# A graph network kernel: wide VectorE operands moved into PSUM, and nine wide products in the fourth loop

## The chip, the core and the metric

The kernel runs on one core of a Trainium2 chip. The time is device microseconds (us) from launch to the end of the program. The engines are TensorE (PE, its weight loads PEld), VectorE (DVE), ScalarE (ACT), GpSimd (POOL) and SyncE (SP). They run their own instruction streams and meet in semaphores. SBUF and PSUM have 128 partitions; PSUM has eight banks of 512 f32 columns.

## The reference

There are 12,500 nodes of 32 features and 400,000 edges, sorted by destination. Four layers run one after the other. Each takes `h = relu(layernorm(x))`, makes a message for every edge from the row of `h` at its source, sums the messages by destination, and adds the result to `x`:

```
L0: msg = h[src] * pattern                  ; x += mean over dst + h
L1: score = (Q[dst] . K[src]) * scale       ; softmax over dst ; x += h + (sum alpha V[src]) @ Wo
L2: msg = h[src]                            ; x += (sum over dst) @ W
L3: msg = sum over c of sh[c] * h[src] @ T_c, c = 0..8  ; x += sum over dst
```

## The kernel before, in words

The edges lie in four groups of 100,000. A chunk takes 800 consecutive edges of each group, so a layer has 125 chunks: 25 turns of a loop over a ring of `RING = 5` slots. In SBUF a chunk's gathered rows are `rows` (128 x 800: 25 columns j of 32 features, for 128 edges each). A transpose in 32 x 32 blocks, written with a step of 25 elements (`by_edge`), turns them so that a partition holds one feature of one group and the 800 edges lie along it in order. A scan along the edges (`keep * state + message`, where `keep` is 0 at a new destination) sums by destination; a second transpose turns the sums back and ScalarE's queue stores them.

The rows come in two ways. **POOL** gathers 25 minus `PE_COLS` columns of a chunk, one indirect DMA for each column (`rows<-h_table,idx`). **TensorE** makes the other columns ("tiles"): DVE compares keys with a target (`bit_hot<-keys,target`, L710), ACT casts the result to a one-hot matrix (`one_hot<-bit_hot`, L440), PE multiplies it in 14 matmuls with the table `h_parts` (L535) into a PSUM bank, and DVE masks (L731) and reduces (L737) the result into `rows`. Such a *pick* is L731, L710 (which makes the one-hot matrix for the tile `TILE_BUFS` further on) and L737. `PE_COLS` is 7, 7, 7, 7, 8 in layers 0 and 2, 4 in layer 1 and 2 in layer 3 of before. `TILE_BUFS[l]` banks and one-hot buffers stand in a ring. In front of a tile's matmuls PE waits for its one-hot matrix and for the pick of the tile that held the buffer:

```
pe.wait_ge(one_hot_cast, tile_at(one_hot_base, l, c, i + 1, ...))
pe.wait_ge(tile_used, tile_at(tile_base, l, c, i + 1 - TILE_BUFS[l], ...))
```

All orders are written out by hand. The tiles picked during chunk c are those of chunk c+1.

**Layer 1** (attention). DVE turns the rows (L955) and the queries (L957), scans the queries (L961), multiplies (`prod`, L962), does two picks, and waits for the scores; then it runs the maximum scan (L968), two subtractions (L971, L972), two more picks, and, once ACT has made two exponentials, a product, two scans, a scaled add and two transposes back. PE's loop body is: the four tiles of chunk c+1, then, after `prod` of chunk c, the score matmuls (L584). ACT copies the scores from PSUM to SBUF (L477).

**Layer 2** is picks, one transpose (L1045), one scan (L1024), one transpose back (L1027).

**Layer 3** works on halves of 400 edges: for each of nine coefficients c and two halves, PE spreads coefficient c over its group's partitions (`spread`, L602, into one of three banks), DVE multiplies with the rows (L1100), and PE multiplies with `bd_t` and adds into `acc` (`couple`, L609). A pick is done at two places of the 18 steps. At the chunk's end DVE splits the next chunk's coefficients into three bf16 parts (L1069 to L1073) and turns them (L1076), then scans and turns back the messages, which ACT has copied from `acc` (L510).

Of the kernel before, what the change touches and what calls it, by code (L numbers as in the profile page):

```python
# [43 lines left out]
D = 32  # L44
# [10 lines left out]
PE_COLS = ((7, 7, 7, 7, 8), (4,) * RING, (7, 7, 7, 7, 8), (2,) * RING)  # L55
PE_MAX = max(max(c) for c in PE_COLS)
BIT_BUFS = (3, 2, 3, 2)
TILE_BUFS = (3, 4, 4, 2)
# [3 lines left out]
HALF = CH // 2  # L62
# [4 lines left out]
def gnn_kernel(nc, x_in, src_c, src_pe, dst_c, dst_w, pattern_c, sh_c, wq, wk, wv, wo, w2, w3,  # L67
# [12 lines left out]
    assert all(len(set(PE_COLS[l])) == 1 and PE_COLS[l][0] % TILE_BUFS[l] == 0 for l in (1, 3))  # L80
# [6 lines left out]
    keep_rows = nc.dram_tensor("keep_rows", [NCH, G, CH], F32, kind="Internal").ap()  # L87
    sums = nc.dram_tensor("sums", [E, D], F32, kind="Internal").ap()
# [5 lines left out]
    with ExitStack() as ctx:  # L94
# [46 lines left out]
        sh_parts, shT = u[:, 0:CH // 2].bitcast(BF16), u[:, CH // 2:CH].bitcast(BF16)  # L141
        sh_rest = d[:, 0:J * SH].rearrange("p (j c) -> p j c", c=SH)
        rise = qT
# [43 lines left out]
        banks = [ctx.enter_context(nc.psum_tensor(f"bank{b}", [P, 512], F32)) for b in range(6)]  # L187
        bcast = banks[0:3]
        tile_banks = banks[3:6] + banks[0:2]
        node_ps = banks[5]  # L190
        acc = ctx.enter_context(nc.psum_tensor("acc", [P, 2, 512], F32))
# [14 lines left out]
        prod_ready, score_ready, score_copied, nb_ready = sem("prod_ready"), sem("score_ready"), sem("score_copied"), sem("nb_ready")  # L206
        decay_in, decay_ready, p_in, p_ready = sem("decay_in"), sem("decay_ready"), sem("p_in"), sem("p_ready")
        mx_ready, rise_ready, mz_m_ready = sem("mx_ready"), sem("rise_ready"), sem("mz_m_ready")
        shT_ready = sem("shT_ready")
        bcast_ready, weighted_ready, weighted_used = sems("bcast_ready", 3), sems("weighted_ready", 3), sems("weighted_used", 3)  # L210
        msg_copied = sem("msg_copied")
# [19 lines left out]
        def gathers(l, t, r):  # L231

            each = 16 * (J - PE_COLS[l][r])
            return t * each + (each + (16 * TURNS * (J - PE_COLS[l - 2][r]) if l >= 2 else 0))
# [36 lines left out]
        def _(sp):  # L271
# [36 lines left out]
            for l in range(LAYERS):  # L308
# [4 lines left out]
                if l == 1:  # L313
                    sp.wait_ge(keep_stored, 16 * NCH + START)
                load_keys(l, None, 0)
                load_keys(l, None, 1)
                with sp.Fori(0, TURNS) as t:
                    for r in range(RING):
# [98 lines left out]
        def _(act):  # L417
            for s in (*outs_stored, score_copied, msg_copied, keep_stored):
                act.sem_inc(s, START)
# [51 lines left out]
            with act.Fori(0, TURNS) as t:  # L471
                for r in range(RING):
# [3 lines left out]
                    act.wait_ge(score_ready, n)  # L476
                    nc.scalar.activation(s_sb.rearrange("p (a c) -> p a c", a=2), acc[:, :, 0:HALF], ACT.Copy).then_inc(score_copied, 1)  # L477
# [3 lines left out]
                    nc.scalar.activation(d, rise, ACT.Relu, scale=-1.0).then_inc(p_in, 1)  # L481
# [762 lines left out]
```

## Time and profile before

| | |
|---|---|
| median of three runs | 15134.62 us (15128.14 to 15138.26) |
| the profiled execution, its time | 15161.35 us |
| its span, first to last instruction | 15159.3 us |
| busy share: PE, DVE, ACT, POOL | 72%, 83%, 22%, 74% |
| layer 0, 1, 2, 3 loops (us from the start) | 95 to 3450, 3763 to 7575, 7790 to 10710, 10898 to 15000 |

Matmuls are pipelined, so a busy PE isn't a PE at its peak. "Granted clock" is TensorE's clock as a share of its higher level. Idle time is put down to what came last by the profile.

### The profile page before, as it was taken

The page shows a single profiled execution, that of the slowest core. Times are in us where ns is not written, and L with a number is a line of the kernel's source. Part 1 is how long each engine was busy: PE and PEld are TensorE (multiplying, and loading weights), DVE is VectorE, ACT ScalarE, POOL GpSimd, SP SyncE. Part 2 cuts the span into 40 slices and gives each one's busy share as a digit, 9 for nine tenths or more (in the row PEclk, how much of TensorE's full clock was granted, in tenths as well). Part 3 has the DMA queues.
Part 4 walks back from the last instruction along what each step waited for, and adds up shares of the span by engine and source line. Part 5 has one row for each costly group of instructions (what it writes and reads, how often), then busy time and mean ns, then how long its engine had stood idle before and what let it go on. Part 6 is the DMA issues. An engine that isn't in the chain of part 4 may idle for free.

```text
span 15159.3 us, 163549 instructions
## 1 busy us (share of the span) xinstructions
PE 10883.4 (72%) x46407; PEld 8608.1 (57%) x46407; DVE 12546.4 (83%) x15779; ACT 3296.9 (22%) x3678; POOL 11252.0 (74%) x10446
## 2 busy tenths in 40 slices
PE   7888888882555555555559999999477777777774
PEld 6777777772444444444458888888344444444442
DVE  9999999994888888888878888888677777777775
ACT  2222222221232332323222222222100000000000
POOL 6777777776777777777767777777777767767764
PEclk9999999995777777777779999999788888888887
DMA  3223232221222222222222222222111111111111
GB/s 96 79 76 86 85 86 82 70 83 37 70 70 70 70 69 69 67 73 65 62 50 60 57 57 56 57 61 57 35 45 42 42 43 44 41 44 41 44 40 28
DMA packets 804938, 912.35 MB, mean 60 GB/s; under 512 B 378156, under 2 KB 619796, under 8 KB 804648
## 3 DMA queue, kind: packets, MB, share of 16 engines
q1 hardware_dynamic: 381232, 428.79, 10.1%
q0 software_dynamic: 334144, 173.32, 7.1%
q10 hardware_dynamic: 89400, 308.84, 5.1%
q14 instruction: 153, 1.25, 0.0%
q8 instruction: 9, 0.15, 0.0%
HBM read 589.71 MB, written 320.30 MB: 60 GB/s over the span
## 4 chain that ended last, share of the span: by engine, by line
POOL 37%; issue 22%; PE 20%; DVE 19%; ACT 1%; DVEq 1%; DMA 0%; POOLq 0%; SPq 0%; ACTq 0%
POOL rows L401 35%; PE acc L609 9%; PE bank L535 7%; DVE rows L737 4%; POOL outs L411 2%; PE bank L602 2%; DVE work L1024 2%; DVE work L1100 2%; DVE outs L1027 1%; DVE work L1094 1%; PE acc L560 1%; DVE work L819 1%; DVE work L830 1%; DVE work L828 1%; DVE tile_rows L731 1%
## 5 line engine op out<-in xcount | busy, mean ns | idle before, releaser
L401 POOL DMA_INDIRECT rows<-h_table,idx x9950 | 10767.8, 1082 | 3515.2 <-issue 3391.7
L535 PE MATMUL bank<-h_parts,one_hot 128*128 128x448 f32 x35980 | 8116.7, 387 | 623.0 <-ACT one_hot L440 622.3
L535 PEld LDWEIGHTS bank<-h_parts,one_hot 128*128 128x128 f32 x35980 | 7147.9, 200 | 1619.0 <-issue 894.2
L440 ACT ACTIVATE one_hot<-bit_hot 128x896 fp32r<-128x896 bf16 x1977 | 1852.5, 950 | 6390.6 <-DVE bit_hot L710 6390.6
L609 PE MATMUL acc<-work,bd_t 128*128 128x400 f32 x4500 | 2107.6, 562 | 946.6 <-DVE work L1100 946.6
L737 DVE TENSOR_REDUCE rows<-tile_rows 128x32 f32<-128x448 f32 x2570 | 2482.5, 966 | 0.0
L1100 DVE TENSOR_TENSOR work<-bank,work 128x400 f32<-128x400 f32 x2250 | 1219.6, 570 | 968.2 <-PE bank L602 935.0
L731 DVE TENSOR_TENSOR tile_rows<-bank,h_mask 128x448 f32<-128x448 f32 x2570 | 1597.2, 621 | 406.0 <-PE bank L535 130.6
L609 PEld LDWEIGHTS acc<-work,bd_t 128*128 128x128 f32 x4500 | 888.5, 212 | 1637.0 <-DVE work L1100 1138.5
L584 PE MATMUL acc<-work,group_ones 128*128 128x400 f32 x500 | 379.3, 914 | 1483.5 <-DVE work L962 1483.5
L710 DVE TENSOR_TENSOR bit_hot<-keys,target 128x896 bf16<-128x896 int16 x1977 | 1215.9, 615 | 8.7 <-issue 7.8
L584 PEld LDWEIGHTS acc<-work,group_ones 128*128 128x128 f32 x500 | 146.8, 324 | 1613.5 <-DVE work L962 1531.0
L440 ACT ACTIVATE one_hot<-work 128x896 fp32r<-128x896 bf16 x606 | 578.3, 954 | 1541.0 <-DVE work L710 1541.0
L602 PE MATMUL bank<-work,sel 128*128 128x400 bf16 x2250 | 759.4, 356 | 168.4 <-DVE work L1076 168.4
L955 DVE STREAM_TRANSPOSE work<-rows 128x800 f32<-128x800 f32 x125 | 209.7, 1678 | 438.5 <-DMA rows<-h_table,idx 438.4
L602 PEld LDWEIGHTS bank<-work,sel 128*128 128x128 bf16 x2250 | 222.9, 104 | 552.8 <-DVE work L1076 215.0
L560 PE MATMUL acc<-work 128*128 128x98 bf16 x3125 | 233.0, 253 | 405.2 <-DVE work L819 405.2
L411 POOL DMA_INDIRECT outs<-sums,end_row x294 | 290.3, 987 | 288.1 <-DMA sums<-outs 131.5
L1076 DVE STREAM_TRANSPOSE work<-work 128x800 bf16<-128x800 bf16 x126 | 491.3, 3899 | 4.3
L1024 DVE TENSOR_TENSOR_SCAN work<-dwin,work 128x800 f32<-128x800 f32 x250 | 477.9, 1911 | 6.7
L560 PEld LDWEIGHTS acc<-work 128*128 128x128 bf16 x3125 | 208.1, 124 | 452.4 <-DVE work L819 360.5
L1027 DVE STREAM_TRANSPOSE outs<-work 128x800 f32<-128x800 f32 x250 | 424.6, 1698 | 42.8 <-DVE work L1024 42.8
(175 smaller groups left out, 6308.8 us busy)
## 6 DMA issues: line engine op xcount, KB each, us to landing
rows<-h_table,idx POOLq DMA_INDIRECT x9950
sums<-outs ACTq DMA_DIRECT2D x375, 400.0 KB, 2.5
dwin<-keep_rows SPq DMA_DIRECT2D x1500, 100.0 KB
attn<-outs ACTq DMA_DIRECT2D x125, 800.0 KB, 3.3
dwin<-dst_w SPq DMA_DIRECT2D x500, 100.1 KB
edge_in<-pattern_c SPq DMA_DIRECT2D x125, 400.0 KB, 3.3
q_edges<-work ACTq DMA_DIRECT2D x25, 2000.0 KB
edge_in<-q_edges SPq DMA_DIRECT2D x125, 400.0 KB, 3.3
```

The costliest lines, as they stand in the source:

```text
L401: nc.gpsimd.indirect_dma_start(out=rows[:, r, j * D:(j + 1) * D], out_offset=None, in_=h_table[:, :], in_offset=bass.IndirectOffsetOnAxis( ...
L411: nc.gpsimd.indirect_dma_start(out=node_rows[:, k * width:(k + 1) * width], out_offset=None, in_=table[:, :], in_offset=bass.IndirectOffse ...
L440: nc.scalar.activation(one_hots[i % TILE_BUFS[l]][:, :, :], bit_hots[i % BIT_BUFS[l]], ACT.Copy).then_inc(one_hot_cast, 1)
L535: last = nc.tensor.matmul(tile_banks[b][:, 0:H0 * D], one_hots[b][:, h1, :], h_parts[:, part, h1 * H0 * D:(h1 + 1) * H0 * D], start=(h1 == ...
L560: last = nc.tensor.matmul(acc[:, 0, 0:KT], one_hot_lo[:, j, :], one_hot_hi[:, j, :], start=(j == 0), stop=(j == J - 1))
L602: nc.tensor.matmul(bcast[n % 3][:, 0:HALF], sel[:, n // 2, :], shT[:, half_n], start=True, stop=True).then_inc(bcast_ready[n % 3], 1)
L609: nc.tensor.matmul(acc[:, n % 2, 0:HALF], bd_t[:, n // 2, :], weighted[n % 3][:, 0:HALF], start=(n // 2 == 0), stop=(n // 2 == SH - 1)).th ...
L710: nc.vector.tensor_tensor(pairs(bit_hots[i % BIT_BUFS[l]]), pairs(keys[:, chunk % RING, q * P:(q + 1) * P].unsqueeze(1)).broadcast_to(by_p ...
L731: nc.vector.tensor_tensor(tile_rows[:, :].rearrange("p (h f) -> p h f", f=D), tile_banks[b][:, 0:H0 * D].rearrange("p (h f) -> p h f", f=D ...
L737: nc.vector.reduce_sum(rows[:, chunk % RING, j * D:(j + 1) * D], tile_rows[:, :].rearrange("p (h f) -> p f h", f=D), axis=AX_X).then_inc(p ...
L1024: then(nc.vector.tensor_tensor_scan(O, keeps[r], messages, last_of(O), ALU.mult, ALU.add))
L1100: nc.vector.tensor_tensor(weighted[n % 3][:, 0:HALF], bcast[n % 3][:, 0:HALF], hT[:, (n % 2) * HALF:(n % 2 + 1) * HALF], ALU.mult).then_in ...
```

## The change

1. PSUM becomes one tensor of eight banks. Pairs of banks serve as wide tiles of 800 columns: `in_ps` (banks 0, 1), `qh_ps` (2, 3), `acc_wide` (6, 7). Tile banks are listed by layer in `TILE_BANKS`; `TILE_BUFS[1]` goes from 4 to 2.
2. Layers 0, 1 and 2: the transposes of rows (layer 1: of the queries) write to `in_ps`; scans, products and subtractions take one operand from PSUM, some write to it. In layer 0 the product comes after the transpose and its other operand, the pattern, is laid out transposed by the host.
3. Layer 1: ACT's copy of the scores is gone (DVE reads them in PSUM); ACT's second exponential and its masked copy write to PSUM.
4. The split of the coefficients moves from layer 3 to layer 2, over contiguous rows of 225 that the host has transposed. ACT stores the three parts to DRAM (`sh_split`), and layer 3 loads them as rows by edge, so the transpose L1076 is gone.
5. Layer 3: nine products of 800 columns over two PSUM pairs in place of 18 of 400 over three banks; `PE_COLS` is 4, 3, 4, 3, 4 in place of 2. The loop is skewed: the next chunk's transpose and first two products stand around the scan and the transpose back. ACT's copy of the messages is gone.

```diff
-PE_COLS = (..., (4,) * RING, (7, 7, 7, 7, 8), (2,) * RING)
+PE_COLS = (..., (4,) * RING, (7, 7, 7, 7, 8), (4, 3, 4, 3, 4))
-TILE_BUFS = (3, 4, 4, 2)
+TILE_BUFS = (3, 2, 4, 2)
+TILE_BANKS = ((4, 5, 7), (4, 5), (2, 3, 4, 5), (4, 5))
+SPANS = (slice(0, 512), slice(512, CH))
...
+        wide = [psum[:, 1024 * w:1024 * w + CH] for w in range(4)]
+        bcast, acc_wide = wide[0:2], wide[3]
+        in_ps, qh_ps = wide[0:2]
...  layer 0, DVE
-                    nc.vector.tensor_tensor(prod, rows[:, r, :], edge_in[:, r, :], ALU.mult)...
+                    nc.vector.transpose(by_edge(in_ps), rows[:, r, :])...
-                    then(nc.vector.transpose(by_edge(hT), prod))
+                    nc.vector.tensor_tensor(in_ps, in_ps, edge_in[:, r, :], ALU.mult)...
...  layer 1, DVE and PE
-                    then(nc.vector.tensor_tensor_scan(qh, keeps[r], qT, last_of(qh), ...))
-                    nc.vector.tensor_tensor(prod, qh, hT, ALU.mult).then_inc(prod_ready, 1)
+                    then(nc.vector.tensor_tensor_scan(qh_ps, keeps[r], in_ps, last_of(qh_ps), ...))
+                    nc.vector.tensor_tensor(prod, qh_ps, hT, ALU.mult).then_inc(prod_ready, 1)
                     pick_next(1, t, r, range(2))
...
-                    v.wait_ge(score_copied, chunk_no(0, t, r, START))
-                    nc.vector.tensor_tensor_scan(mx[:, 1:CH + 1], nb, s_sb, ...)
+                    v.wait_ge(score_ready, n)
+                    nc.vector.tensor_tensor_scan(mx[:, 1:CH + 1], nb, acc_wide, ...)
...
                 gather_next(1, c, range(PE_COLS[1][0]))
                 pe.wait_ge(prod_ready, c + 1)
-                pe.wait_ge(score_copied, c + START)
+                pe.wait_ge(mz_ready, c + START)
...  layer 3, PE
+                    spread(t, r, 0)
+                    spread(t, r, 1)
+                    gather_tile(3, t, ahead[0], per_turn[3])
+                    for n in range(SH):
+                        couple(t, r, n)
+                        if n + 2 < SH:
+                            spread(t, r, n + 2)
+                        if n % 2 and n // 2 + 1 < len(ahead):
+                            gather_tile(3, t, ahead[n // 2 + 1], per_turn[3])
...  layer 3, DVE
+                for n in range(2, SH):
+                    if n % 2 == 0 and n // 2 - 1 < len(ahead):
+                        pick(3, t, ahead[n // 2 - 1])
+                    weigh(t, r, n)
...
+                    tensor_product(t, r)
+                    next_rows(t, r)
+                    weigh(t, r + 1, 0)
+                    scan_messages(t, r)
+                    weigh(t, r + 1, 1)
+                    turn_messages(t, r)
```

Where instructions moved. DVE at the seam of two chunks in layer 3, before: `bank` is the spread coefficient, L1069 to L1076 the split and its transpose, the SCALAR_TENSOR_TENSOR row is the scan.

```order
L1100 TENSOR_TENSOR work<-bank,work 128x400 x3
L1069 CAST work<-edge_in 128x25x9
...
L1073 TENSOR_TENSOR work<-work 128x25x9
...
L1076 STREAM_TRANSPOSE work<-work 128x25x32
...
L1024 SCALAR_TENSOR_TENSOR work<-dwin,work 128x800
...
L1027 STREAM_TRANSPOSE outs<-work 128x800
L1094 STREAM_TRANSPOSE work<-rows 128x25x32
```

The same seam after the change: L1090 turns the next chunk's rows, L1098 is a product, L1113 the scan, L1120 the transpose back, L742, L721 and L748 are the pick.

```order
L1090 STREAM_TRANSPOSE work<-rows 128x25x32
...
L1098 TENSOR_TENSOR work<-psum,work 128x800
...
L1113 SCALAR_TENSOR_TENSOR work<-dwin,work,psum 128x800
...
L1120 STREAM_TRANSPOSE outs<-work 128x800
...
L742 TENSOR_TENSOR tile_rows<-psum,h_mask 128x448
...
L721 TENSOR_TENSOR bit_hot<-keys,target 128x896
L748 TENSOR_REDUCE rows<-tile_rows 128x32
```

The split and its transpose have left the seam, and a product of the next chunk now stands ahead of the scan.

DVE at the seam of two chunks in layer 2, after the change: L1041 is the transpose back, which a pick followed directly before; L1060 to L1064 are the split.

```order
L1041 STREAM_TRANSPOSE outs<-work 128x800
...
L1060 CAST work<-edge_in 128x225
...
L1061 TENSOR_TENSOR work<-edge_in,work 128x225
L1063 CAST work<-work 128x225
...
L1064 TENSOR_TENSOR work<-work 128x225
```

Four operations have come in between the transpose back and the next chunk's picks.

## Rows read from the trace of the kernel before

**Rows 1.** By layer: busy us (count) of PE, PEld, DVE, ACT, POOL; clock; DMA.
```profile
95.00:3450.00 3355.00, 2942.74 (x15662) 2655.77 (x15662) 3162.64 (x4181) 854.56 (x896) 2532.47 (x2202) 0.93 0.28 80
3763.00:7575.00 3812.00, 2087.07 (x7444) 1627.03 (x7444) 3401.92 (x3376) 1164.28 (x1398) 2989.45 (x2604) 0.73 0.24 68
7790.00:10710.00 2920.00, 2682.75 (x12496) 2418.30 (x12494) 2527.07 (x3176) 852.40 (x894) 2251.43 (x2193) 0.96 0.22 57
10898.00:15000.00 4102.00, 2999.48 (x10193) 1782.78 (x10194) 2971.70 (x4099) 339.86 (x372) 2890.78 (x2852) 0.86 0.17 42
```

**Rows 2.** First transpose of each chunk, layers 1, 2, 3: ns, first and last start.
```profile
L955 DVE STREAM_TRANSPOSE work<-rows x125: 1665/1674/1725, 3763.6 to 7547.3; 128x800 f32<-128x800 f32 x125
...
L1045 DVE STREAM_TRANSPOSE work<-rows x125: 1666/1736/1806, 7790.7 to 10710.8; 128x800 f32<-128x800 f32 x125
...
L1094 DVE STREAM_TRANSPOSE work<-rows x125: 1661/1672/1687, 10898.3 to 14988.2; 128x800 f32<-128x800 f32 x125
```

**Rows 3.** Timeline, layer 1: start us, us, engine, line, what [idle before, releaser].
```profile
6027.78 3.03 PE L584 MATMUL acc<-work,group_ones 128*128 128x400 f32 x4 [9.73 <-DVE work L962]
6032.66 7.92 PE L535 MATMUL bank<-h_parts,one_hot 128*128 128x448 f32 x28 [1.84 <-ACT one_hot L440]
6040.85 6.03 PE L535 MATMUL bank<-h_parts,one_hot 128*128 128x448 f32 x28 [0.27 <-ACT one_hot L440]
...
7030.12 1.67 DVE L955 STREAM_TRANSPOSE work<-rows 128x800 f32<-128x800 f32 x1 [3.87 <-DMA rows<-h_table,idx]
...
7036.94 0.61 DVE L710 TENSOR_TENSOR bit_hot<-keys,target 128x896 bf16<-128x896 int16 x1
...
7040.39 1.88 DVE L968 TENSOR_TENSOR_SCAN mx<-work,mx 128x800 f32<-128x800 f32 x1
...
7059.40 1.67 DVE L955 STREAM_TRANSPOSE work<-rows 128x800 f32<-128x800 f32 x1 [1.47 <-DMA rows<-h_table,idx]
```

**Rows 4.** Timeline, one chunk of layer 2 with eight picks.
```profile
9008.01 1.71 DVE L1045 STREAM_TRANSPOSE work<-rows 128x800 f32<-128x800 f32 x1 [2.92 <-DMA rows<-h_table,idx]
...
9009.76 1.89 DVE L1024 TENSOR_TENSOR_SCAN work<-dwin,work 128x800 f32<-128x800 f32 x1
9010.64 1.76 POOL L401 DMA_INDIRECT rows<-h_table,idx  x1 [0.30 <-issue]
...
9014.54 0.61 DVE L710 TENSOR_TENSOR work<-keys,target 128x896 bf16<-128x896 int16 x1
...
9016.27 18.10 PE L535 MATMUL bank<-h_parts,one_hot 128*128 128x448 f32 x79 [1.78 <-ACT one_hot L440]
...
9029.65 0.62 DVE L731 TENSOR_TENSOR tile_rows<-bank,h_mask 128x448 f32<-128x448 f32 x1 [0.75 <-PE bank L535]
...
9032.18 1.75 DVE L1045 STREAM_TRANSPOSE work<-rows 128x800 f32<-128x800 f32 x1 [0.47 <-DMA rows<-h_table,idx]
```

**Rows 5.** Timeline, layer 3.
```profile
11501.41 0.83 PE L609 MATMUL acc<-work,bd_t 128*128 128x400 f32 x2
...
11502.25 0.83 PE L609 MATMUL acc<-work,bd_t 128*128 128x400 f32 x2
...
11504.39 1.52 DVE L1100 TENSOR_TENSOR work<-bank,work 128x400 f32<-128x400 f32 x3
...
11505.11 0.94 POOL L401 DMA_INDIRECT rows<-h_table,idx  x1 [0.30 <-issue]
...
11513.37 0.38 DVE L1069 CAST work<-edge_in 128x225 bf16<-128x225 f32 x1
...
11515.10 3.90 DVE L1076 STREAM_TRANSPOSE work<-work 128x800 bf16<-128x800 bf16 x1
```

**Rows 6.** DVE groups by form: out<-in, shape, count | busy us, mean ns | idle before.
```profile
L731 DVE TENSOR_TENSOR tile_rows<-bank,h_mask 128x448 f32<-128x448 f32 x2570 | 1597.2, 621 | 406.0 <-PE bank L535 130.6 <-DVE h_mask L719 75.7 <-DVE work L830 24.0
...
L906 DVE TENSOR_TENSOR work<-work 128x448 f32<-128x448 f32 x84 | 52.5, 625 | 2.9
...
L910 DVE STREAM_TRANSPOSE work<-work 128x448 f32<-128x448 f32 x21 | 13.6, 645 | 0.7
```

More of the change, by code:

```diff
@@ L229, in use, with gathers @@
             return t + (l * TURNS + 1 + more)
-        def gathers(l, t, r):
+        def gathers(l, t, r, more=0):
             each = 16 * (J - PE_COLS[l][r])
-            return t * each + (each + (16 * TURNS * (J - PE_COLS[l - 2][r]) if l >= 2 else 0))
+            return t * each + (each * (1 + more) + (16 * TURNS * (J - PE_COLS[l - 2][r]) if l >= 2 else 0))
         per_turn = [sum(c) for c in PE_COLS]
@@ L581, in _ @@
                 pe.wait_ge(prod_ready, c + 1)
-                pe.wait_ge(score_copied, c + START)
-                for a in range(2):
-                    last = nc.tensor.matmul(acc[:, a, 0:HALF], group_ones[:, :], prod[:, a * HALF:(a + 1) * HALF],
-                                            start=True, stop=True)
+                pe.wait_ge(mz_ready, c + START)
+                for cols in SPANS:
+                    last = nc.tensor.matmul(acc_wide[:, cols], group_ones[:, :], prod[:, cols], start=True, stop=True)
                 last.then_inc(score_ready, 1)
@@ L605, in couple @@
[L605 to L622 removed]
+                    pe.wait_ge(shT_loaded[r], t * 16 + 16)
@@ new lines, in spread, with couple @@
+                for cols in SPANS:
+                    last = nc.tensor.matmul(bcast[n % 2][:, cols], sel[0:SH_ROWS, n, :], shT[r][:, cols], start=True, stop=True)
+                last.then_inc(bcast_ready, 1)
+            def couple(t, r, n):
+                pe.wait_ge(weighted_ready, t * (RING * SH) + (r * SH + n + 1 + START))
+                if n == 0:
+                    pe.wait_ge(msg_scanned, t * RING + (r + START))
+                for cols in SPANS:
+                    last = nc.tensor.matmul(acc_wide[:, cols], bd_t[:, n, :], weighted[n % 3][:, cols],
+                                            start=(n == 0), stop=(n == SH - 1))
+                last.then_inc(weighted_used, 1)
@@ new lines, in _ @@
+            gather_first(3)
+            with pe.Fori(0, TURNS) as t:
+                for r in range(RING):
+                    ahead = tiles(3, r + 1, range(PE_MAX))
+                    spread(t, r, 0)
[7 more added lines that the diff above has]
+                            gather_tile(3, t, ahead[n // 2 + 1], per_turn[3])
@@ L1108, in _, with next_rows, weigh @@
-            steps[0] += NCH * per_chunk3
+            pick_first(3)
+            def next_rows(t, r):
+                r1, more = (r + 1) % RING, (r + 1) // RING
+                v.wait_ge(rows_gathered[1][r1], gathers(3, t, r1, more))
+                v.wait_ge(picked, tile_no(tile_base, 3, t, first_tile(3, r + 2)))
+                nc.vector.transpose(by_edge(hT), rows[:, r1, :]).then_inc(rows_used[r1], 1)
+                v.wait_ge(rows_used[r1], use(3, t, START + more))
+            def weigh(t, r, n):
+                at = r * SH + n
+                v.wait_ge(bcast_ready, t * (RING * SH) + (at + 1 + SPREAD_START))
+                v.wait_ge(weighted_used, t * (RING * SH) + (at + START))
+                nc.vector.tensor_tensor(weighted[n % 3], bcast[n % 2], hT, ALU.mult).then_inc(weighted_ready, 1)
```

217 lines of the change are left out of this document (102 added, 115 removed).

## The prediction

> **What bounds the kernel now.** I read the busy time by layer first, since the four layers have different limits. [rows 1] shows DVE busy for 3163 of 3355 us in layer 0: DVE sets it. In layer 2, PE (2683 of 2920), DVE (2527) and POOL stand close together. POOL's busy time leaves out 0.30 us in front of each gather, which is its own issue [rows 5]; with it layer 2's 2193 gathers take 2251 + 658 = 2909 us, the whole stretch, so POOL sets it. Layer 1 has 2604 gathers: 2989 + 781 = 3770 of 3812, POOL again, and DVE's first transpose of a chunk waits there for gathered rows [rows 3]. In layer 3 POOL comes to 2891 + 856 = 3747 of 4102, and DVE and PE pass work back and forth with neither full.
>
> The first and last start of each chunk's first transpose [rows 2] give the time of one chunk over 124 steps: 30.51 us in layer 1, 23.55 in layer 2, 32.98 in layer 3.
>
> Then I looked for what lengthens a gather. It takes 0.94 us beside products that read PSUM and SBUF [rows 5], but 1.76 beside the scan of layer 2, which reads two SBUF operands and ends at 9011.65, 0.75 us before the gather does [rows 4]. Mean gathers are 1.15 us in layers 0 and 1 and 1.03 and 1.01 in layers 2 and 3 [rows 1]. This is what the PSUM operands can take away: 0.2 us for each gather of layer 1, 0.1 in layers 2 and 3. DVE's own operations don't show the meeting: a product from PSUM takes 621 ns and one of two SBUF operands of the same size 625 [rows 6].
>
> **Layer 0: nothing.** DVE does the same operations in another order and is the limit. A faster POOL only waits longer for it.
>
> **Layer 1: a new wait.** POOL's floor falls to 21 gathers of 0.94 + 0.30, that is 26.0 us, below DVE's own cycle: from 7030.12 to 7059.40, less the 1.47 of waiting, 27.81 us [rows 3]. With nothing else changed the chunk would go from 30.5 to about 28. But layer 1 now has two tile buffers in place of four. PE's program is still four tiles of chunk c+1, then the scores of chunk c. With four buffers all four tiles could be made before `prod` of chunk c was. With two, the third tile needs the pick of the first, which also makes its one-hot matrix, and DVE does that pick after `prod`. So the scores, for which DVE waits after two picks, stand behind two tiles that can't begin before those picks. I walk one chunk from its first transpose:
> - to the one-hot operation of its first pick: 7036.94 - 7030.12 = 6.82 [rows 3];
> - from there to the first matmul of the tile, through ACT's cast: 9016.27 - 9014.54 = 1.73 [rows 4];
> - two tiles, 28 matmuls: PE has been idle some 9 us by then, and in [rows 3] 28 matmuls after a pause take 7.92 and the next 28, right behind, 6.03. I take 7.7;
> - the scores, now right behind tiles and so at the higher clock: two passes of what a pair in layer 3 does in 0.83 [rows 5], 1.66;
> - into DVE 0.1, and from the maximum scan to the next chunk's first transpose 7059.40 - 1.47 - 7040.39 = 17.54 [rows 3]. ACT's copy was hidden by the picks, so its removal gives nothing here.
>
> The sum is 35.55 us. Against 30.51 that is 5.04, times 125 = **+630 us**. What is late next is everything on DVE behind the scores. Bounds: both tiles at the higher clock, 6.03, give 33.9 (+420); 8.0 for the tiles and scores at the 3.03 they take now [rows 3] give 37.2 (+840).
>
> **Layer 2: about even.** POOL loses the scan's 0.82 (1.76 - 0.94 [rows 4]). 17.8 gathers of 1.24 are 22.1, and what one-hot operations still block is what is left of the excess, 17.8 x 0.09 - 0.82 = 0.8: 22.9 in all. DVE gains work. Its chunk with eight picks lasts 24.17, of which 0.47 and 0.75 are waits: 22.95 [rows 4]; from the first pick's second operation (9014.54) to the eighth pick's first (9029.65), less the wait, 14.4 us hold a little under seven picks, 2.1 each, so a mean chunk with 7.2 picks needs 21.3. The split adds 15.10 - 13.37 = 1.73 [rows 5], nothing hides it, and DVE comes to 23.0. PE needs 7.2 tiles of 3.02 = 21.7. With three engines so close I take 23.2 in place of 23.55: **-45 us** (0 to -90). The extra load and store of a chunk go over SP's and ACT's queues, which are five slots ahead or wait for DVE anyway.
>
> **Layer 3: the gain.** POOL gathers 21.4 columns in place of 23: 26.5 us and about 0.1 for each of 3.6 one-hot operations, 26.9. PE: 18 halves of spread and couple at 0.84 (the spacing in [rows 5]) are 15.1, whether cut at 400 or at 512 + 288, and 3.6 tiles of 3.02 are 10.9: 26.0. DVE: nine products of at most 1.02 (twice 1.52 / 3, [rows 5]), 3.6 picks of 2.1, transposes of 1.67 and 1.7 and a scan of 1.9: 22.0; the split and the transpose of 3.90 [rows 5] are gone from the seam. I walked the loop from DVE's last product of a chunk. PE does the last couple (1.4), two spreads (2.1) and a tile (5.2), while DVE turns rows (1.7), multiplies (2.8) and scans (4.7), so the first couple finds its scan done. From there PE is never without work for long: with four tiles ahead the next last product ends at 27.6 (the fourth pick waits for the fourth tile), with three at 24.3; the mean is 26.3. POOL and PE are both near 26.5 and I take 27.2, some loss between them. Against 32.98 that is 5.8, times 125 = **-720 us** (26.9 gives -760, 29 gives -500). PE's granted clock was 0.86 there and 0.96 in layer 2, where it is as full as it will be here [rows 1], so I take the higher level, 2.4 GHz.
>
> **Writes into PSUM.** No row shows DVE writing PSUM, or a stepped access to it. For the transposes into `in_ps`, one in each of layers 0, 1 and 2, the lower bound is a transpose without a step: 645 ns for 448 elements [rows 6], so at most 1.15 for 800; the same transpose into SBUF takes 1.67 [rows 2]; the upper bound is the 3.90 of the bf16 one [rows 5]. I take 1.67, the same operation with the same step. For scans and products I take no extra, as for reads [rows 6]. The page "VectorE: DVE Perf Modes" of the Trainium skill (section on the TRN2 errata) gives a fixed 120 cycles with a PSUM source against 58 in SBUF, 65 ns more at 0.96 GHz. The 621 against 625 ns of [rows 6] doesn't show it. By the page the sum would end some 115 us higher (an estimate: 14 operations on DVE's path in layers 0 to 2, 125 times).
>
> **Sum.** 0 + 630 - 45 - 720 = -135 us. It is made on the profiled execution (span 15159.3, own time 15161.35); the median of the runs is 27 us below that time, and I take the same difference off it: 15135 - 135 = **15,000 us**. About 0.2% (30 us) is what a measurement of this kernel tells from no change.
>
> **Rivals.**
> - *The transposes into PSUM don't pay for their step.* At 1.15 they save 0.52 on DVE's path in layers 0 and 1 (130 us) and some 0.2 in layer 2, where POOL is next (25): 14,845. For it: a transpose without a step is clearly cheaper in SBUF [rows 6], and PSUM is another memory. Against it: no row, only that the step costs in SBUF [rows 2].
> - *Operations that touch PSUM each cost more.* At 60 ns on 14 x 125 operations the gain shrinks to 30 us and the answer is no change, about 15,105; at 80 ns it is gone. Reads speak against it [rows 6], writes are open. The skill's page named above gives this price for a PSUM source.
> - *Slower: PE stays at the lower clock through the chain of layer 1.* At half the rate its 28 matmuls take twice 6.03 and the scores 3.03: a chunk of 41.3 us, a loss of 1350, and 15,720 in all; it decides as soon as layer 1's chunk passes 36.9 us. For it: a granted clock of 0.73 in layer 1, a mix of the levels 1.2 and 2.4 GHz [rows 1], and two pauses in each chunk. Against it: the second 28 matmuls of [rows 3] ran at full rate after 8 us of work.
> - *Layer 3's engines fall into step* rather than overlap, 28.5 us or more: 15,160, no change.
>
> **Chances.** Forecast 45% (its own range 14,870 to 15,100), free step 27%, dear PSUM 10%, cold PE 12% (mostly in part, 15,170 to 15,300), lockstep 6%. Faster: 0.42 + 0.27 + 0.04 = 0.73; same: 0.03 + 0.04 + 0.02 = 0.09; slower: 0.02 + 0.12 + 0.04 = 0.18. The range runs from the free step with a good layer 3 to a partly cold PE: 14,720 to 15,240.
>
> **What the changed profile would show.** Layer 1: DVE's longest wait is the maximum scan on PE's score matmuls, 6 to 8 us a chunk, and no more waits for rows; its chunk is near 35.5. Gathers of layers 1 and 3 take under 1.0 us on average. Layer 2: chunk near 23.2, DVE almost without idle time. Layer 3: chunk near 27, PE busy over 90% at a clock of 0.95. The transpose into PSUM shows its price in its own group. I am wrong if scores in layer 1 start right behind `prod`, if the chunk of layer 3 stays near 30, or if an operation that writes PSUM is far from its SBUF twin.

## The result, and the profile after

The changed kernel takes 14596.49 us (median of 8 runs, 14590.95 to 14610.7) against 15131.38 (8 runs of before): a ratio of 0.9648, 95% interval 0.9638 to 0.9659. It is 535 us faster where 135 were forecast, and lies below the low end of the range, 14,720. The profiled executions differ by 573 us (spans 15159.3 and 14586.6), and the layers show where.

Busy time by layer in the kernel after, columns as in [rows 1]; each window runs from the first to the last chunk's first transpose:

```profile
102.30:3266.20 3163.90, 2837.83 (x15597) 2564.04 (x15596) 3049.78 (x4169) 852.38 (x894) 2310.53 (x2197) 0.96 0.30 85
3582.90:7827.80 4244.90, 2143.99 (x7440) 1803.92 (x7440) 3297.85 (x3348) 1068.75 (x1263) 2487.35 (x2603) 0.75 0.22 61
8077.00:10899.70 2822.70, 2638.63 (x12493) 2379.78 (x12491) 2610.59 (x3672) 851.96 (x894) 2152.00 (x2193) 0.98 0.28 71
11110.20:14416.90 3306.70, 3219.36 (x12835) 2147.15 (x12833) 2585.34 (x2929) 421.61 (x443) 2503.13 (x2631) 0.99 0.21 55
```

The first transpose of each chunk in the kernel after, which answers to [rows 2] (ns as least/median/most, first and last start):

```profile
L836 DVE STREAM_TRANSPOSE psum<-rows x125: 1003/1018/1031, 102.3 to 3266.2; 128x800 f32<-128x800 f32 x125
L967 DVE STREAM_TRANSPOSE work<-rows x125: 1611/1653/1733, 3582.9 to 7827.8; 128x800 f32<-128x800 f32 x125
L1068 DVE STREAM_TRANSPOSE psum<-rows x125: 1003/1018/1030, 8077.0 to 10899.7; 128x800 f32<-128x800 f32 x125
L1090 DVE STREAM_TRANSPOSE work<-rows x124: 1695/1711/1768, 11110.2 to 14416.9; 128x800 f32<-128x800 f32 x124
```

For layer 0 of before the first operation on a chunk's rows was the product:

```profile
L825 DVE TENSOR_TENSOR work<-rows,edge_in x125: 970/981/1002, 102.9 to 3447.1; 128x800 f32<-128x800 f32 x125
```

The span between first and last start, over 124 steps (123 in layer 3), is the time of a chunk; 125 times the difference is the layer's share:

| layer | chunk before | chunk after | measured, us | forecast, us |
|---|---|---|---|---|
| 0 | 26.97 | 25.52 | -182 | 0 |
| 1 | 30.51 | 34.23 | +465 | +630 |
| 2 | 23.55 | 22.76 | -98 | -45 |
| 3 | 32.98 | 26.88 | -762 | -720 |
| sum | | | -577 | -135 |

Two things are seen at once. L836 and L1068 write PSUM with the step with which L1090 writes SBUF, and take 1018 ns rather than 1711. And layer 1 became slower, as forecast. One of its chunks in the kernel after (timeline, columns as in [rows 3]):

```profile
5912.94 1.68 DVE L967 STREAM_TRANSPOSE work<-rows 128x800 f32<-128x800 f32 x1
5914.43 1.09 DVE L969 STREAM_TRANSPOSE psum<-edge_in 128x800 f32<-128x800 f32 x1
...
5919.17 0.61 DVE L721 TENSOR_TENSOR bit_hot<-keys,target 128x896 bf16<-128x896 int16 x1
...
5929.70 1.88 DVE L980 TENSOR_TENSOR_SCAN mx<-work,mx,psum 128x800 f32<-128x800 f32 x1 [6.97 <-PE psum L590]
...
5947.13 1.68 DVE L967 STREAM_TRANSPOSE work<-rows 128x800 f32<-128x800 f32 x1
...
5920.89 7.42 PE L541 MATMUL psum<-h_parts,one_hot 128*128 128x448 f32 x28 [7.81 <-ACT one_hot L448]
5928.15 1.51 PE L590 MATMUL psum<-work,group_ones 128*128 128x512 f32 x4
```

DVE waits 6.97 us for the scores (L590), PE makes them right behind 28 matmuls of two tiles (L541), and these began only after the first pick's one-hot operation (L721) and ACT's cast. Over the whole run DVE's longest waits are led by this one:

```profile
DVE mx L980 <- PE psum L590: 872.1, 125, 8.3
```

### The profile page after: what moved, and what is told of

Its sections match the earlier page's. It is cut to its first block, busy times and chain, and to the rows that moved or that the text cites. A ratio compares the mean times of both kernels' runs of the same rounds, so it can differ in the third digit from the quotient of the medians.

```text
span 14586.6 us, 169344 instructions
## 1 busy us (share of the span) xinstructions
PE 11070.3 (76%) x49235; PEld 9063.1 (62%) x49235; DVE 12083.3 (83%) x15127; ACT 3295.7 (23%) x3628; POOL 10066.2 (69%) x10246
## 3 DMA queue, kind: packets, MB, share of 16 engines
q14 instruction: 149, 1.22, 0.0%
## 4 chain that ended last, share of the span: by engine, by line
POOL 35%; DVE 26%; issue 21%; PE 16%; ACT 2%; DVEq 0%; DMA 0%; POOLq 0%; SPq 0%; ACTq 0%
POOL rows L409 32%; PE psum L541 13%; DVE rows L748 4%; POOL outs L419 2%; DVE bit_hot L721 2%; DVE psum L973 2%; DVE mx L980 2%; DVE work L991 2%; DVE work L989 2%; DVE tile_rows L742 2%; DVE outs L1000 2%; ACT one_hot L448 1%; DVE work L967 1%; DVE work L830 1%; PE psum L590 1%
## 5 line engine op out<-in xcount | busy, mean ns | idle before, releaser
L409 POOL DMA_INDIRECT rows<-h_table,idx x9750 | 9581.8, 983 | 4125.4 <-issue 4002.4
L541 PE MATMUL psum<-h_parts,one_hot 128*128 128x448 f32 x38808 | 8821.4, 389 | 2447.8 <-ACT one_hot L448 2447.4
L541 PEld LDWEIGHTS psum<-h_parts,one_hot 128*128 128x128 f32 x38808 | 7761.4, 202 | 3371.4 <-issue 2598.5
L748 DVE TENSOR_REDUCE rows<-tile_rows 128x32 f32<-128x448 f32 x2772 | 2669.4, 963 | 0.0
L742 DVE TENSOR_TENSOR tile_rows<-psum,h_mask 128x448 f32<-128x448 f32 x2772 | 1721.2, 621 | 659.5 <-PE psum L541 427.2
L617 PE MATMUL psum<-work,bd_t 128*128 128x512 f32 (+1 forms) x4500 | 1748.7, 514 | 100.0 <-DVE work L1098 85.4
L721 DVE TENSOR_TENSOR bit_hot<-keys,target 128x896 bf16<-128x896 int16 x2177 | 1341.6, 616 | 10.7 <-issue 10.7
L617 PEld LDWEIGHTS psum<-work,bd_t 128*128 128x128 f32 x4500 | 806.5, 193 | 822.0 <-issue 577.7
L1098 DVE TENSOR_TENSOR work<-psum,work 128x800 f32<-128x800 f32 x1125 | 1098.5, 986 | 225.2 <-PE psum L608 175.8
L608 PE MATMUL psum<-work,sel 108*128 108x512 bf16 x2250 | 553.6, 336 | 0.0
L830 DVE TENSOR_TENSOR work<-work,iota 128x3200 bf16<-128x3200 int16 x250 | 396.4, 1626 | 4.3
L721 DVE TENSOR_TENSOR work<-keys,target 128x896 bf16<-128x896 int16 x606 | 373.5, 616 | 0.0
```

The costliest lines, as they stand in the source:

```text
L409: nc.gpsimd.indirect_dma_start(out=rows[:, r, j * D:(j + 1) * D], out_offset=None, in_=h_table[:, :], in_offset=bass.IndirectOffsetOnAxis( ...
L541: last = nc.tensor.matmul(banks[TILE_BANKS[l][b]][:, 0:H0 * D], one_hots[b][:, h1, :], h_parts[:, part, h1 * H0 * D:(h1 + 1) * H0 * D], st ...
L608: last = nc.tensor.matmul(bcast[n % 2][:, cols], sel[0:SH_ROWS, n, :], shT[r][:, cols], start=True, stop=True)
L617: last = nc.tensor.matmul(acc_wide[:, cols], bd_t[:, n, :], weighted[n % 3][:, cols], start=(n == 0), stop=(n == SH - 1))
L721: nc.vector.tensor_tensor(pairs(bit_hots[i % BIT_BUFS[l]]), pairs(keys[:, chunk % RING, q * P:(q + 1) * P].unsqueeze(1)).broadcast_to(by_p ...
L742: nc.vector.tensor_tensor(tile_rows[:, :].rearrange("p (h f) -> p h f", f=D), banks[TILE_BANKS[l][b]][:, 0:H0 * D].rearrange("p (h f) -> p ...
```

## Experiments

Each result is the median of its own runs, with the ratio to the kernel before on the same chip. Chunk times are worked out as above.

**1. Scores ahead of the last two tiles** (`scores_first`):

```diff
-gather_next(1, c, range(PE_COLS[1][0]))
+gather_next(1, c, range(2))
 ... waits, score matmuls ...
+gather_next(1, c, range(2, PE_COLS[1][0]))
```

> The kernel after, with PE's order in layer 1 changed: two tiles of the next chunk, then the scores, then the other two tiles (two buffers as in the kernel after). Theory (the wait of 7.0 us in each chunk comes from scores standing behind two tiles that can't begin before DVE's picks): the wait of the maximum scan goes, the chunk falls from 34.23 us to DVE's own cycle, 34.23 - 7.0 = 27.2, or somewhat over (to 28.5) if a pick now waits for its tile; 125 chunks: 14,596 - 125 x 6.7 = about 13,760 us (13,720 to 13,880). Rival (the wait is PE's slow clock in layer 1 or the shared PSUM region of the scores, not the order): the wait stays at 5 us or more, the time at 14,350 or more.

13716.13 us, ratio 0.9064 (0.9049 to 0.9079). The chunk of layer 1, and PE and DVE around the scores in this kernel:

```profile
L968 DVE STREAM_TRANSPOSE work<-rows x125: 1616/1656/1714, 3591.4 to 6964.3; 128x800 f32<-128x800 f32 x125
...
5012.19 3.04 PE L590 MATMUL psum<-work,group_ones 128*128 128x512 f32 x4 [6.48 <-DVE work L975]
5014.63 6.91 PE L541 MATMUL psum<-h_parts,one_hot 128*128 128x448 f32 x28
...
5016.41 1.86 DVE L981 TENSOR_TENSOR_SCAN mx<-work,mx,psum 128x800 f32<-128x800 f32 x1
```

The chunk is 27.20 us: the 34.23 less the 7.0 of waiting. The scores now take 3.04 us behind a pause of PE, at a granted clock of 0.50, twice the 1.51 they took behind tiles at 1.00, and still end before the maximum scan is due, which no longer waits. Theory confirmed. A slow clock alone is not the cause, as the layer's mean granted clock hardly rose (0.77 in place of 0.75).

**2. Four buffers** (`four_buffers`):

```diff
-TILE_BUFS = (3, 2, 4, 2);  TILE_BANKS[1] = (4, 5)
+TILE_BUFS = (3, 4, 4, 2);  TILE_BANKS[1] = (2, 3, 4, 5)
-tensor_tensor_scan(qh_ps, ...); tensor_tensor(prod, qh_ps, hT, ...)
+tensor_tensor_scan(qh, ...);    tensor_tensor(prod, qh, hT, ...)
```

> The kernel after with four tile buffers in layer 1 in place of two, PE's order unchanged; for their banks the scan qh goes back from PSUM to SBUF, so the product of scores has two SBUF operands again. Theory (buffers and order together make the wait): the four tiles are ready ahead of the chunk, scores start right behind the product, the chunk falls from 34.23 to 27.5 to 28.3 us (POOL is blocked by one more operation): 13,760 to 13,860 us. Rival (the order alone makes it, whatever the buffers): the wait of 7 us stays, 14,590.

13759.7 us, ratio 0.9094 (0.9079 to 0.911), layer 1's chunk 27.21 us. (The 44 us over experiment 1 lie in layer 3, which this edit leaves alone: its chunk is 27.23 in place of 26.89.) With PE's order unchanged, four buffers remove the wait as well: it takes both, the order and the two buffers, to make it.

**3. Two buffers in the kernel before** (`before_two_buffers`):

```diff
-TILE_BUFS = (3, 4, 4, 2)
+TILE_BUFS = (3, 2, 4, 2)
...  layer 1, ACT
+cast_next(1, t, r, range(2))
 act.wait_ge(score_ready, n)
 nc.scalar.activation(s_sb..., acc..., ACT.Copy)...
-cast_next(1, t, r, range(2))
```

> The kernel before with two tile buffers in layer 1 in place of four and nothing of the PSUM operands (ScalarE's casts of two one-hot matrices moved ahead of its copy of the scores, which it needs with two buffers). Theory (two buffers alone make the new wait): DVE waits for the copied scores in each chunk; 6.82 + 1.73 + 7.3 + 1.5 + 0.9 for ScalarE's copy + 17.5 = 35.8 us in place of 30.51, that is +660 us: 15,790 (15,600 to 15,900). Rival (the wait comes from the wide score region in PSUM that scores, differences and the copied maximum share): no new wait, 15,130.

15843.55 us, ratio 1.0472 (1.0454 to 1.0489). Layer 1's chunks, and DVE's wait there in this kernel:

```profile
L955 DVE STREAM_TRANSPOSE work<-rows x125: 1617/1657/1721, 3724.9 to 8239.6; 128x800 f32<-128x800 f32 x125
...
DVE mx L968 <- ACT work L478: 1057.5, 124, 9.2
```

36.41 us a chunk, 5.9 more than before: the wait comes without any PSUM operand. The changed kernel carries this loss too, and it is covered there by what the other layers gained.

**4. Transposes into SBUF again** (`turns_in_sbuf`), layers 0, 1 and 2:

```diff
-transpose(by_edge(in_ps), rows[:, r, :])      # layers 0 and 2
+transpose(by_edge(hT), rows[:, r, :])
-transpose(by_edge(in_ps), edge_in[:, r, :])   # layer 1
+transpose(by_edge(qT), edge_in[:, r, :])
```

> The kernel after with the transposes that write PSUM in layers 0, 1 and 2 writing SBUF again; layer 0's multiplication reads that SBUF row and still writes PSUM, the scans of layers 1 and 2 read SBUF. Theory (a stepped write costs 1.7 us for 800 elements in SBUF and 1.0 in PSUM, and that is what the forecast priced wrongly): chunk of layer 0 from 25.5 to 26.2 us (+89 us), of layer 1 from 34.2 to 34.8 (+75), of layer 2 from 22.8 to 23.5 (+90): about 14,850 us. What then still separates layer 0 from the 26.97 of the kernel before, 0.75 us a chunk, is the order of its operations. Rival (the transpose is cheap because of what lies before it or what it reads, not of where it writes): the transposes stay near 1.0 us, the time at 14,600 to 14,700, the rest being POOL in layer 2.

14868.71 us, ratio 0.9826 (0.9809 to 0.9842): 272 us are given back. The same lines as above, and the windows of layers 1 and 2, in this kernel:

```profile
L836 DVE STREAM_TRANSPOSE work<-rows x125: 1677/1720/1808, 102.8 to 3319.1; 128x800 f32<-128x800 f32 x125
L967 DVE STREAM_TRANSPOSE work<-rows x125: 1616/1657/1730, 3635.2 to 8014.9; 128x800 f32<-128x800 f32 x125
L1068 DVE STREAM_TRANSPOSE work<-rows x125: 1667/1722/1798, 8266.5 to 11182.6; 128x800 f32<-128x800 f32 x125
...
3635.20:8014.90 4379.70, 2131.59 (x7440) 1790.67 (x7440) 3369.24 (x3349) 1068.75 (x1263) 2579.83 (x2603) 0.72 0.21 59
8266.50:11182.60 2916.10, 2680.81 (x12492) 2414.51 (x12491) 2693.59 (x3673) 851.62 (x894) 2245.49 (x2192) 0.97 0.27 69
```

Chunks are 25.94, 35.32 and 23.52 us: +0.42, +1.09 and +0.75. The destination sets the price of the transpose. Layer 0 gives back less than the 0.70 of the operation: PE's tiles, for which DVE waited 26.1 us in that layer of the kernel after, are now waited for 5.9, which is 0.16 a chunk, and DVE's busy time grows by 0.58 a chunk only (3122.32 us less 3049.78). Layer 1 gives back more: 0.6 is the transpose, and 0.5 the 28 matmuls of the two tiles, which take 7.79 us on average in place of 7.27 at a mean granted clock of 0.72 in place of 0.75, so that the wait for the scores grew to 7.5 us. The total is near the expected 14,850 because these two misses have opposite signs. In layers 1 and 2 a scan reads two SBUF operands again, and POOL's gathers take 92.5 and 93.5 us more in 124 chunks (2579.83 less 2487.35, 2245.49 less 2152.00): 0.75 a chunk for one such scan. In layer 0, where the product reads two SBUF operands, they take 57.7 us less (2252.82 in place of 2310.53): it depends on what else the gathers meet, and there POOL sets nothing. In layer 2, where POOL's gathers and their 0.30 us of issue fill the window (2152.00 + 2193 x 0.30 = 2810 of 2823 us in the kernel after), this is the whole 0.75, and the transpose costs nothing there.

**5. The other side of the step** (`sums_in_psum`): sums (and layer 1's maxima) are scanned into PSUM, so that the transposes back read it.

```diff
-tensor_tensor_scan(O, keep, in_ps, last_of(O), ...)
+tensor_tensor_scan(qh_ps, keep, in_ps, last_of(qh_ps), ...)   # layer 0; acc_wide in layer 2
-scalar_tensor_tensor(out=mz, ...)
+scalar_tensor_tensor(out=acc_wide, ...)                       # layer 1; its O goes to in_ps
```

> The kernel after with the sums of layers 0, 1 and 2 (and the maxima of layer 1) scanned into PSUM, so that the transposes back to rows read PSUM with their step and write SBUF without one; layer 1 adds a copy of one column. Theory (neither side of a step costs in PSUM): these transposes go from 1.73 to about 1.02 us: layer 0 by 0.3 to 0.7 us a chunk, layer 1 by 1.2, layer 2 by 0.3 or so since TensorE and POOL are next there: 14,320 to 14,420 us. Rival (only writes skip it; a stepped read costs the same from PSUM): 14,600 to 14,640.

14482.0 us, ratio 0.9559 (0.9543 to 0.9575). DVE's groups of the transposes back in layers 0, 1 and 1 (columns as in [rows 6]):

```profile
L845 DVE STREAM_TRANSPOSE outs<-psum 128x800 f32<-128x800 f32 x125 | 125.8, 1006 | 0.0
L999 DVE STREAM_TRANSPOSE outs<-psum 128x800 f32<-128x800 f32 x125 | 127.0, 1016 | 6.8
L1000 DVE STREAM_TRANSPOSE outs<-psum 128x800 f32<-128x800 f32 x125 | 127.0, 1016 | 4.3
```

A stepped read from PSUM costs no more than a stepped write: 1.02 us. The total missed its expectation by 60 us or more. Layer 0 gained 0.76 a chunk, but layer 1 only 0.09 in place of 1.2, and layer 2 0.06 in place of 0.3. In layer 1 the wait for the scores grew to 945.8 us in 124 chunks, 7.6 each, and DVE waited 0.35 a chunk at the new seam. Most of the 1.4 us taken off the two transposes went there: 0.6 into the wait, 0.35 into the seam, 0.2 into the copied column. The longer wait lies in the two tiles: their 28 matmuls took 7.94 us on average in place of 7.27, at a mean granted clock of 0.72 in the layer in place of 0.75, and the scores 1.51 in both. Why the clock was lower stays open.

**6. Both together** (`best`): the edits of experiments 1 and 5.

> Scores ahead of the last two tiles in layer 1, as in the first experiment, together with the sums scanned into PSUM. Theory (stepped reads from PSUM are cheap too): layer 1's chunk goes from 27.2 to POOL's floor of 21 x 1.255 = 26.4 us, layers 0 and 2 lose 0.3 each: 13,716 - 125 x 1.4 = about 13,540 us (13,480 to 13,620). Rival (stepped reads cost as in SBUF): 13,720 to 13,760.

13580.71 us, ratio 0.8963 (0.8948 to 0.8978): the fastest version here. Layer 1 in this kernel:

```profile
L968 DVE STREAM_TRANSPOSE work<-rows x125: 1670/1689/1727, 3487.8 to 6830.9; 128x800 f32<-128x800 f32 x125
...
L409 POOL DMA_INDIRECT rows<-h_table,idx x2603 | 2548.7, 979 | 793.2 <-issue 793.2
```

POOL's gathers and their issue, 2548.7 + 793.2, fill the 3343 us of the 124 chunks: 26.96 each. POOL is the bound again, at a lower level, so only 0.24 of DVE's 1.4 us shows there. The expected floor of 26.4 had priced a gather with its issue at 1.255 us; here it is 1.284. That the total still fell into the expected range is partly luck: layer 0 gained 0.83 a chunk where 0.3 was expected, and made up for layers 1 and 2 (0.24 for 0.8, 0.05 for 0.3).

**7. Layer 3, columns** (`l3_two_columns`):

```diff
-PE_COLS = (..., (4, 3, 4, 3, 4))
+PE_COLS = (..., (2,) * RING)
```

> The kernel after with two columns of each chunk of layer 3 made by TensorE, as in the kernel before, in place of 4, 3, 4, 3, 4; POOL gathers 23 columns again. Theory (layer 3 in the kernel after is bound by TensorE, 25.9 us of 26.9, with POOL close behind; with two columns POOL is the bound): 23 gathers of 0.953 + 0.30 = 28.8 us a chunk in place of 26.9, about 14,596 + 125 x 1.9 = 14,835 us (14,800 to 14,900), still 4 us under the 32.98 of the kernel before. Rival (the loop of products is the bound, the columns don't matter): the chunk stays at 26.9 or falls with TensorE's tiles, 14,600 or less.

14860.02 us, ratio 0.981 (0.9794 to 0.9827). Layer 3's chunks in this kernel, and DVE's wait:

```profile
L1090 DVE STREAM_TRANSPOSE work<-rows x124: 1659/1673/1687, 11116.2 to 14684.4; 128x800 f32<-128x800 f32 x124
...
DVE work L1090 <- DMA rows<-h_table,idx: 733.5, 123, 7.8
```

29.01 us, and DVE waits 6 us a chunk for rows: POOL binds. So of layer 3's 6.1 us, 2.1 are lost when the 1.6 columns alone go back from PE to POOL, and 4.0 come from the rest of its change.

**8. Layer 3, the seam in its old order** (`l3_seam_in_turn`):

```diff
 tensor_product(t, r)
-next_rows(t, r); weigh(t, r + 1, 0); scan_messages(t, r); weigh(t, r + 1, 1); turn_messages(t, r)
+scan_messages(t, r); turn_messages(t, r); next_rows(t, r); weigh(t, r + 1, 0); weigh(t, r + 1, 1)
```

> The kernel after with the seam of layer 3 in the order of before: after the last product of a chunk the scan and the transpose of its messages, and only then the next chunk's rows and first two products. Theory (TensorE is never without work for long because the next chunk's first product is made ahead of the scan): the first product then comes 1.9 + 1.7 us later, the first couple can start 2.6 us after TensorE's tile has ended, the chunk goes from 26.9 to 29.0 to 29.6 us: 14,860 to 14,940. Rival (the gain of layer 3 is POOL's and the wide products' alone, the order at the seam is hidden behind TensorE's tile and spreads): 14,600.

15074.17 us, ratio 0.995 (0.9934 to 0.9967); the chunk is 30.68, 3.8 more and not the 2.1 to 2.7 expected. PE at the seam in the kernel after, a tile and the first couple:

```profile
12511.07 3.13 PE L541 MATMUL psum<-h_parts,one_hot 128*128 128x448 f32 x14
12514.04 1.50 PE L617 MATMUL psum<-work,bd_t 128*128 128x512 f32 x4
```

The same in this kernel:

```profile
12508.81 3.14 PE L541 MATMUL psum<-h_parts,one_hot 128*128 128x448 f32 x14
12515.54 3.03 PE L617 MATMUL psum<-work,bd_t 128*128 128x512 f32 x4 [3.59 <-DVE work L1098]
```

PE waits 3.59 us for the product, and the first couple after the pause takes 3.03 in place of 1.50: twice as long, at a granted clock of 0.50, the lower of PE's two levels, where the tile before the pause had 1.00. PE's waits for the product over layer 3 (us, times, longest), in the kernel after and then in this one:

```profile
PE psum L617 <- DVE work L1098: 72.7, 23, 3.6
```

```profile
PE psum L617 <- DVE work L1098: 416.6, 123, 3.7
```

That is 2.8 us a chunk more, and PE's busy time grows by 1.1 a chunk (3357.43 us in place of 3219.36). The expectation had priced a pause of 2.6 us and not the slower work behind it. Taken back alone, the order at the seam costs 3.8 us, the columns 2.1 (experiment 7): nearly the whole 6.1 of the layer. What the wide products do by themselves, no run shows.

**9. One operand back in SBUF** (`best_two_sbuf`): experiment 6 with the query scan writing SBUF, so that `prod` reads two SBUF operands.

```diff
-tensor_tensor_scan(qh_ps, ...); tensor_tensor(prod, qh_ps, hT, ...)
+tensor_tensor_scan(qh, ...);    tensor_tensor(prod, qh, hT, ...)
```

> The fastest kernel so far (scores ahead of the last two tiles, sums in PSUM), in whose layer 1 POOL is never without a gather (2549 us of gathers and 793 of issue in 3343), with one operand put back: the query scan writes SBUF, so the product of the scores reads two SBUF operands. Nothing else changes. Theory (POOL's gather can't go on while DVE reads two SBUF operands, which is what the PSUM operands remove): the chunk of layer 1 grows by 0.5 to 0.9 us, 65 to 115 us in all: 13,645 to 13,700. Rival (POOL's gathers became shorter for another reason, fewer bytes moved or DVE's order): 13,581, within 20 us.

13596.4 us, ratio 0.8986 (0.8974 to 0.8998), whose interval overlaps that of experiment 6; the chunk is 27.05 against 26.96. The theory's price failed, and the time is the rival's. POOL's gathers around the product (L975) in this kernel:

```profile
5009.04 0.94 POOL L409 DMA_INDIRECT rows<-h_table,idx  x1 [0.30 <-issue]
5010.29 1.22 POOL L409 DMA_INDIRECT rows<-h_table,idx  x1 [0.30 <-issue]
...
5009.70 0.99 DVE L975 TENSOR_TENSOR work<-work 128x800 f32<-128x800 f32 x1
...
L409 POOL DMA_INDIRECT rows<-h_table,idx x2603 | 2559.5, 983 | 793.3 <-issue 793.3
```

The same two in experiment 6, where the product reads one operand from PSUM:

```profile
5002.22 0.94 POOL L409 DMA_INDIRECT rows<-h_table,idx  x1 [0.30 <-issue]
...
5001.66 0.99 DVE L975 TENSOR_TENSOR work<-psum,work 128x800 f32<-128x800 f32 x1
```

The gather that had begun before the product isn't touched; the one that begins 0.40 us before the product's end is 0.28 longer, and its twin in experiment 6, with 0.43 left, keeps its 0.94. So blocking is real for the product too, and what counts is what is left of the operation when a gather starts. In each of the 124 chunks one gather begins while the product runs; with 0.2 to 0.4 us left it takes 1.18 us in the median, with 0.4 to 0.6 left 1.27, with 0.6 or more 1.49, and 0.32 more than the undisturbed 0.94 on average. Yet POOL's gathers take only 10.8 us more in all (2559.5 less 2548.7), 0.09 a chunk: those that begin during a one-hot operation (L722) lose 0.50 us a chunk where they lost 0.74 in experiment 6. Probably the longer gather shifts the later ones away from these operations; no run tests that. So the price of a product and what it adds to a chunk are two things, and the first is not small. The Trainium skill, "SBUF — State Buffer", section "Who interferes with whom", says that a DVE instruction with two SBUF inputs contends with a GpSimd instruction that reads SBUF, and that the port pair is an exclusive lock; these rows agree.

**10. A wait of layer 0 moved** (`l0_wait_after_turn`):

```diff
-pick_next(0, t, r, range(2, 3))
 v.wait_ge(rows_used[r], use(0, t, START))
+pick_next(0, t, r, range(2, 3))
```

> The kernel after with one wait of layer 0 moved: DVE waits for its transpose to end before the next pick, as the kernel before did, and not after it. Theory (part of what layer 0 gained beyond the cheaper transpose is this drain, 0.19 us of waiting and about 0.1 of lost overlap in each chunk): chunk of layer 0 from 25.5 to 25.8, 14,596 + 35 = about 14,630 us (14,615 to 14,650). Rival (TensorE's tiles are later than the pick anyway and hide it, or the rest is all TensorE's clock): 14,596, within 10 us.

14639.02 us, ratio 0.9676 (0.9663 to 0.9689); layer 0's chunk is 25.82, 0.30 more, as expected, but not made up as expected: DVE's waits for the transpose itself come to 10.7 us in the layer (0.09 a chunk), and its waits for PE's tiles grow from 26.1 to 45.3 us (0.15). The 0.3 us is the price of the moved wait, and not of the drain alone.

## Why the prediction was wrong, point by point

**The failed step** is "Writes into PSUM", in the words "I take 1.67, the same operation with the same step". The value is 1.02 (1.06 for the queries), under even the lower bound of 1.15, which was scaled from a transpose of 448 elements. The rival "the transposes into PSUM don't pay for their step" was what happened, and with it one of the signs of being wrong that the prediction named: an operation that writes PSUM is far from its SBUF twin.

By layers the forecast was off by 442 us, every layer to the same side. Experiment 4 puts 189 of them on this price: 53 in layer 0 and 136 in layer 1, with the longer wait. Its 94 in layer 2 are POOL's, for the scan. An estimate from experiment 4: with these 189 us added to 14,596 the time would have been 14,785, inside the range. The other 253 are layer 0's 129, layer 1's 29, layer 2's 53 and layer 3's 42, so the rival's own 14,845 was 249 us too high as well.

In words of the Trainium skill, "Advanced Engine Details and Errata", section "Memory Cachelines", SBUF has lines of 16 bytes and needs at least two hits on a line. A step of 25 f32 is 100 bytes and never has them: the 1711 ns in SBUF agree. For PSUM that section says that any non-contiguous pattern significantly slows down matmuls; a DVE transpose with such a pattern in PSUM takes 1018 ns here.

**Layer 0: nothing** was wrong by 182 us, and is the second step that failed: a term put at nothing because DVE "is the limit". Of 1.45 us a chunk, 0.42 come back with the transpose (experiment 4) and 0.30 with the moved wait (experiment 10), which "the same operations in another order" passed over. The rest, 0.7, lies partly in tiles that came late. Busy times as in [rows 1] and DVE's waits (us, times, longest) between the first and last chunk of layer 0 before:

```profile
102.90:3447.10 3344.20, 2932.97 (x15597) 2646.99 (x15595) 3152.61 (x4168) 852.28 (x894) 2526.09 (x2197) 0.93 0.28 80
DVE tile_rows L731 <- PE bank L535: 82.3, 103, 1.6
DVE tile_rows L731 <- DVE work L828: 23.8, 124, 0.2
```

The waits after, where no pick waits for the transpose:

```profile
DVE tile_rows L742 <- PE psum L541: 26.1, 64, 1.7
DVE tile_rows L742 <- DVE rows L748: 5.5, 25, 0.5
```

DVE is busy 0.83 us a chunk less (3152.61, then 3049.78), mostly the 0.70 of the transpose, and it waits 0.62 less: 0.45 for PE's tiles, at granted clocks of 0.93 and 0.96, and 0.19 for the end of the transpose (L828), less 0.04 that is new (L748). The wait for the tiles is not all the change's: experiment 3, with layer 0 untouched, shows 46.6 us of waiting for tiles and a chunk of 26.66, 0.3 under the profile of before. What sets it stays open.

**Layer 1: a new wait** was right in mechanism: place, releaser and cause (experiments 1 to 3). Its size was 165 us too large, by terms: 6.23 for 6.82 to the one-hot operation (the cheaper transpose), 1.72 for 1.73, 7.26 for 7.7 for the tiles, 1.51 for 1.66 for the scores, 17.43 for 17.54. Together 1.3 us a chunk. That the chunk without the wait would be "about 28" holds: 27.2.

**Layer 2: about even** came out at 22.76 for 23.2. POOL binds, at 22.7 (experiment 4) where the forecast had 22.9; the 0.3 allowed for DVE's 23.0 beside it wasn't needed. DVE is busy 21.1 us a chunk (2610.59 us in 124 chunks), not "almost without idle time", and at 21.7 in experiment 4 it still didn't bind.

**Layer 3: the gain** was right, 26.88 for 27.2. PE is busy 3219 of 3307 us at a clock of 0.99 and binds, as the "26.0" of PE's work had it; POOL is next (experiment 7), and the walk through the seam, in which PE is never without work for long, is what carries the gain (experiment 8).

**Gathers.** They fell to 0.96 us in layer 1 and 0.95 in layer 3, as said. But layer 1, where most was to be had, could not use it: DVE's wait came first. The reason given, two SBUF operands, holds for the gather that meets the operation, scan or product; how much of it is left in a chunk depends on what the other gathers meet (experiments 4 and 9).

**The other rivals.** PSUM operands aren't dear: products and subtractions from PSUM to PSUM take 999 ns in layer 1, their twins in SBUF before 981 to 1018; `prod`, which reads PSUM and writes SBUF, takes 991 in both kernels. The rows of both kernels, after first:

```profile
L983 DVE TENSOR_TENSOR psum<-psum,mx 128x800 f32<-128x800 f32 x124 | 123.9, 999 | 4.3
```

```profile
L971 DVE TENSOR_TENSOR work<-mx,work 128x800 f32<-128x800 f32 x125 | 124.0, 992 | 4.3
```

The Trainium skill's page "VectorE: DVE Perf Modes", in its section on the TRN2 errata, gives a fixed 120 cycles with a PSUM source against 58. These rows don't show that difference, and the measurement decides. PE did not stay at its lower clock through layer 1's tiles (7.42 us for 28 matmuls, at a granted clock of 0.78), and layer 3's engines didn't fall into step (26.88 us where that rival had 28.5 or more).

## What to carry to other kernels

A bound "from the nearest row" is none where the row leaves out the unknown: both of the transposes' bounds came from rows in SBUF, and the memory itself was the unknown. With 375 such transposes it deserved the widest range. An engine that "is the limit" still has waits, and a new order may take them away: here up to 0.6 us a chunk. When buffers are cut, walk the other engine's written order: what stands behind the work that the missing buffer delays is late too, and moving four matmuls ahead of two tiles gave 880 us here, more than the whole change. And price an operation that blocks a neighbour by what is left of it when the neighbour starts, long ones first, and then count what the neighbour meets next.

## What the runs showed of the hardware

- A DVE transpose of 128 x 800 f32 with a step of 25 elements takes 1.01 to 1.06 us on average when the stepped side is in PSUM, read or written, and 1.66 to 1.75 when it is in SBUF (the kernel after, experiments 4 and 5).
- A POOL gather (0.94 us undisturbed) that begins while DVE reads two SBUF operands is longer by most of what is left of DVE's operation: 1.22 us with 0.40 left of a product (experiment 9), 1.76 with 1.01 left of a scan [rows 4]. A gather that had begun before the product kept its 0.94.
- After pauses of 3.59 and 6.48 us PE's next four matmuls of 512 columns and less took 3.03 and 3.04 us at a granted clock of 0.50, in place of 1.50 at 1.00 (experiments 8 and 1).
